# A long convolution over 64 channels: the second stage with the filter in the array for all four channels of a turn

## The chip, the cores and the metric

The kernel runs on one core of a Trainium2 chip. The metric is the device time of one execution in microseconds (us). A core has a matrix engine (TensorE, PE in the profile; PEld are its weight loads), a vector engine (VectorE, DVE), a scalar engine (ScalarE, ACT), GpSimd (POOL) and SyncE (SP), which here issues every DMA. The engines run side by side and wait for each other through semaphores. On TensorE a matmul has one operand that is loaded into the array and stays there (128 x 128), and one that moves through it, of up to 512 columns here; the product goes to PSUM, from where ACT and DVE read it.

## The reference, cut to what matters

`x` holds 4 images of 64 channels, each 256 x 256. Each channel is convolved, causally in both directions, with a filter that is the product of a column filter and a row filter, and `x` times a bias per channel is added:

```
hx = _implicit_filter(z, Xw1, ...)          # three layers of sines and a decay, 256 taps per channel
hy = _implicit_filter(z, Yw1, ...)
k = jnp.einsum('ijk,imk->ijmk', hx, hy)[0]  # 256 x 256 filter per channel, of rank one
k = jnp.transpose(k, (2, 0, 1))
k_f = jnp.fft.rfft2(k, s=(512, 512)) / 512
u_f = jnp.fft.rfft2(x, s=(512, 512))
y = jnp.fft.irfft2(u_f * k_f, s=(512, 512))[..., :256, :256]
out = y + x * bias[:, None, None]
```

Since the filter is of rank one, the convolution is two one-dimensional ones, each a product with a triangular matrix that holds the 256 taps, shifted by one from row to row.

## The kernel before

At first the two filter networks are computed (some 15 us), their taps are written reversed to a table in HBM (`filters_reversed`), and for every channel a shifted copy of them is loaded into `t_stage` (256 KB: 128 partitions, each one tap further, of both filters). ACT and DVE split it into `t_hi` and `t_lo`, two parts of lower precision; `t_raw` is a copy of its second half.

The rest is a loop of 16 turns (`ITERS`) of 4 channels (`TURN`). A channel has two pairs of images, so that a turn has 8 pairs, numbered q = 0 to 7 (`PAIRS`); channel q // 2 of the turn is of the kind `KINDS[q // 2]`, "D" for data or "T" for turned. For each pair:

- ACT and DVE split the first half of its rows, `x_raw`, into `x_hi` and `x_lo` (`split_x`, lines 302 and 391).
- PE, first stage (`stage1`): x is in the array and the filter moves through it. For each of 2 images and 2 halves of the columns there is one `product` (lines 223 to 226): three matmuls of 256 columns on the hi and lo parts, and one of 128 columns on the raw second half of the rows. The result `psz` has x's columns on its partitions. It is the same for both kinds.
- ACT and DVE take `psz` out and split it into `z_hi` and `z_lo` (lines 310 to 313, 400, 404). For "D" only the first half of z is split, and read backwards; the second half is copied whole to `z_raw`. For "T" all of z is split.
- PE, second stage: for "D" (`stage2_data`) z is in the array, again by four `product` calls, 16 matmuls. The result `psy` lies as x does. For "T" (`stage2_filter`) the filter is in the array and both images of z move through it, 512 columns a matmul. Of the four blocks of the triangular matrix one is zero, so there are three blocks of three matmuls, nine (lines 261 to 263). The result is turned, x's columns on the partitions.
- DVE adds x times the bias (`finish_y`): for "D" from `x_raw` (line 417), for "T" from `x_side`, a second copy of x that the host has laid out turned and reversed (line 421). The host turns such channels back at the end.
- SP stores the output (512 KB, line 154), loads x of the same pair for the next turn (512 KB, line 143), and for "T" the side copy (512 KB, line 149). At every second pair it loads a channel's filter for the next turn (line 158).

Each engine's order is written out by hand. PE does the first stage of pair q + 1 and then the second of pair q. ACT and DVE do, in iteration q: the filter's split (q even), `split_x` of pair q + 2, the taking out of z of pair q + 1, and DVE then `finish_y` of pair q. PSUM and the split x and z have two places, used in turn; `x_raw`, `x_side`, `y_out` and the filters have one for every pair or channel of a turn, so loads are asked for most of a turn ahead. All DMAs go through SP's one queue. Before turn 0 SP loads, in this order: x of pairs 0 to 3, the filters of four channels, x of pairs 4 to 7, and the side copies.

The second stage of the two kinds, and what DVE waits for ahead of an output:

```
for ic in range(2):                                    # "D", for each image a
    r = slice(ic * P, ic * P + P)
    mm = product(psy[:, s, a, ic, :], z_hi[:, s, 0, a, r], z_lo[:, s, 0, a, r],
                 z_raw[:, s, a, r], c, 1)

pe.matmul(ps, hi, z_hi[:, s, k, :, :], start=start, stop=False)     # "T", for each block
pe.matmul(ps, lo, z_hi[:, s, k, :, :], start=False, stop=False)
return pe.matmul(ps, hi, z_lo[:, s, k, :, :], start=False, stop=stop)

dve.wait_ge(y_stored[q], 16 * (i + 1))                              # finish_y
if KINDS[q // 2] == "T":
    dve.wait_ge(side_landed[side_slot(q)], 16 * (i + 1))
```

Of the kernel before, what the change touches and what calls it, by code (L numbers as in the profile page):

```python
# [27 lines left out]

KINDS = "DTTT"
TURN = len(KINDS)
PAIRS = 2 * TURN

# [8 lines left out]
def backwards(ap):  # L43
    step, count = ap.ap[-1]
    return bass.AP(ap.tensor, ap.offset + step * (count - 1), [*ap.ap[:-1], [-step, count]])


def build_program(nc, x, xt, networks, bias, decay, out, E, ORDER, S):
# [3 lines left out]
    GROW = S + P  # L52
    TURNED = [c for c in range(TURN) if KINDS[c] == "T"]

    grev = nc.dram_tensor("filters_reversed", (P, GROW), F32, kind="Internal").ap()

    with ExitStack() as ctx:
# [75 lines left out]
        def side_slot(q):  # L133
            return 2 * TURNED.index(q // 2) + q % 2
# [66 lines left out]
        def _(pe):  # L201
# [26 lines left out]
            def stage1(i, pair, first=False):  # L228
                q = pair % PAIRS
                s, c = q % 2, q // 2  # L230
                pe.wait_ge(x_split, PAIRS * i + pair + 1)
                if first:
                    pe.wait_ge(first_split, 1)
                elif q % 2 == 0:
                    pe.wait_ge(t_split, TURN * i + pair // 2 + 1)
                    pe.wait_ge(t_raw_done, TURN * i + pair // 2 + 1)
                for a in range(2):
                    for jc in range(2):
                        j = slice(jc * P, jc * P + P)
                        mm = product(psz[:, s, a, jc, :], x_hi[:, s, a, j], x_lo[:, s, a, j],  # L240
                                     x_raw[:, q, a, 1, j], c, 0)
                    mm.then_inc(z_product, 1)

            def stage2_data(i, q):
                s, c = q % 2, q // 2
                for a in range(2):
                    pe.wait_ge(z_lo_done, 2 * PAIRS * i + 2 * q + a + 1)
                    for ic in range(2):
# [3 lines that stand above are left out]
                    mm.then_inc(y_product, 1)  # L252
# [20 lines left out]
            def iteration(i, last):  # L273
                for q in range(PAIRS):
                    if not last or q + 1 < PAIRS:
                        stage1(i, q + 1)
                    if KINDS[q // 2] == "D":
                        stage2_data(i, q)
# [8 lines left out]
        def _(act):  # L287
# [16 lines left out]
            def evacuate(i, pair):  # L304
                q = pair % PAIRS
                s = q % 2
                for a in range(2):
                    act.wait_ge(z_product, 2 * PAIRS * i + 2 * pair + a + 1)
                    if KINDS[q // 2] == "D":
                        nc.scalar.copy(z_raw[:, s, a, :], backwards(psz[:, s, a, 1, :]))  # L310
# [28 lines left out]
        def _(dve):  # L339
# [54 lines left out]
            def split_z(i, pair):  # L394
                q = pair % PAIRS
                s = q % 2
                for a in range(2):
                    dve.wait_ge(z_hi_done, 2 * PAIRS * i + 2 * pair + a + 1)
                    if KINDS[q // 2] == "D":
                        nc.vector.tensor_tensor(z_lo[:, s, 0, a, :], backwards(psz[:, s, a, 0, :]),  # L400
# [7 lines left out]
            def finish_y(i, q):  # L408
                s = q % 2
                scale = bias_bc[:, bass.ds(TURN * i + q // 2, 1)]  # L410
                dve.wait_ge(y_stored[q], 16 * (i + 1))
                if KINDS[q // 2] == "T":
                    dve.wait_ge(side_landed[side_slot(q)], 16 * (i + 1))
# [88 lines left out]
```

## Time and profile before

| | |
|---|---|
| time, median of 3 runs | 597.12 us (597.02 to 597.23) |
| the profiled execution, its own time | 596.99 us |
| its span, first to last instruction | 595.2 us |
| busy: PE, DVE, ACT | 588.4, 459.8, 276.4 us |
| bytes moved by DMAs | 202.09 MB, 340 GB/s over the span |
| one turn on PE | 35.64 us |

The busy share of PE counts the time in which any matmul is under way; matmuls overlap, so the sum of their single times is more than the span. To see what one step takes, read its start and the next one's in the timeline. The busy share of the DMA engines is the sum of the packets' times over 16 engines. A DMA's time to landing runs from its issue on SP to its semaphore's last step, so it has the time in the queue in it.

### The profile page before, as it was taken

The numbers are of one execution on the slowest core, as the hardware profiler recorded it, in microseconds if no ns is written. First come the engines' busy times: TensorE is split into PE (matmuls) and PEld (weight loads), VectorE is DVE, ScalarE is ACT, GpSimd is POOL, SyncE is SP. The second block draws the span as 40 slices with busy tenths as digits, with TensorE's granted clock in tenths as the row PEclk, the third lists the DMA queues.
The fourth block names the chain that finished last, engine by engine and source line by source line (L and its number), as shares of the span: only waits on it lengthen the run. The fifth ranks groups of instructions, "written<-read, shape, count | busy, mean of one in ns | idle before, by whom it ended". The sixth has DMA issues, their size and how long they took to land.

```text
span 595.2 us, 12550 instructions
## 1 busy us (share of the span) xinstructions
PE 588.4 (99%) x4153; PEld 540.8 (91%) x4153; DVE 459.8 (77%) x745; ACT 276.4 (46%) x585; POOL 0.2 (0%) x4
## 2 busy tenths in 40 slices
PE   8999999999999999999999999999999999999997
PEld 3799999999999999999999999999999999999996
DVE  5487787877878787787877878787787877778785
ACT  2454454454454454454454454454454454454441
POOL 0000000000000000000000000000000000000000
PEclk9999999999999999999999999999999999999999
DMA  4899999999999999999999999999999999999933
GB/s 170 256 394 405 390 331 388 336 348 345 357 379 308 390 342 347 371 319 372 345 368 349 350 380 302 394 333 348 375 329 386 340 357 341 354 378 298 406 159 143
DMA packets 68697, 202.09 MB, mean 340 GB/s; under 512 B 6864, under 2 KB 23504, under 8 KB 68688
## 3 DMA queue, kind: packets, MB, share of 16 engines
q1 hardware_dynamic: 68688, 201.98, 94.4%
q8 instruction: 5, 0.08, 0.1%
q14 instruction: 4, 0.03, 0.0%
HBM read 134.65 MB, written 67.31 MB: 339 GB/s over the span
## 4 chain that ended last, share of the span: by engine, by line
PE 97%; DVE 1%; DMA 1%; ACT 0%; issue 0%; DVEq 0%
PE psz L226 19%; PE psy L261 11%; PE psy L263 11%; PE psy L262 11%; PE psz L223 10%; PE psz L225 10%; PE psz L224 10%; PE psy L226 5%; PE psy L223 3%; PE psy L225 3%; PE psy L224 3%; PE psy L204 1%; DMA t_stage<-filters_reversed 1%; PE psz L217 0%; DMA filters_reversed<-grow 0%; DVE angle L352 0%
## 5 line engine op out<-in xcount | busy, mean ns | idle before, releaser
L313 ACT CAST z_hi<-psz 128x512 fp32r<-128x512 f32 x192 | 112.7, 587 | 227.9 <-PE psz L226 227.9
L226 PE MATMUL psz<-t_raw,x_raw 128*128 128x128 f32 x1024 | 196.5, 273 | 0.0
L404 DVE TENSOR_TENSOR z_lo<-psz,z_hi 128x512 fp32r<-128x512 f32 x192 | 132.5, 690 | 62.4 <-ACT z_hi L313 62.4
L223 PE MATMUL psz<-t_hi,x_hi 128*128 128x256 f32 x512 | 178.3, 348 | 0.5 <-DVE t_lo L429 0.5
L226 PEld LDWEIGHTS psz<-t_raw,x_raw 128*128 128x128 f32 x1024 | 158.7, 191 | 0.0
L421 DVE SCALAR_TENSOR_TENSOR y_out<-x_side,bias_bc,psy 128x512 f32<-128x512 f32 x192 | 142.7, 743 | 14.3 <-PE psy L263 5.2
L225 PE MATMUL psz<-t_hi,x_lo 128*128 128x256 f32 x512 | 144.9, 283 | 0.0
L224 PE MATMUL psz<-t_lo,x_hi 128*128 128x256 f32 x512 | 144.1, 281 | 0.0
L261 PE MATMUL psy<-z_hi,t_hi 128*128 128x512 f32 x288 | 121.5, 422 | 0.0
L263 PE MATMUL psy<-z_lo,t_hi 128*128 128x512 f32 x288 | 113.1, 393 | 0.0
L262 PE MATMUL psy<-z_hi,t_lo 128*128 128x512 f32 x288 | 112.5, 391 | 0.0
L223 PEld LDWEIGHTS psz<-t_hi,x_hi 128*128 128x128 f32 x512 | 97.5, 190 | 4.6 <-issue 0.9
L224 PEld LDWEIGHTS psz<-t_lo,x_hi 128*128 128x128 f32 x512 | 97.9, 191 | 3.8
L225 PEld LDWEIGHTS psz<-t_hi,x_lo 128*128 128x128 f32 x512 | 96.1, 188 | 0.0
L391 DVE TENSOR_TENSOR x_lo<-x_raw,x_hi 128x512 fp32r<-128x512 f32 x128 | 87.6, 685 | 0.1
L302 ACT CAST x_hi<-x_raw 128x512 fp32r<-128x512 f32 x128 | 79.8, 624 | 0.0
L263 PEld LDWEIGHTS psy<-z_lo,t_hi 128*128 128x128 f32 x288 | 54.0, 188 | 12.8
L262 PEld LDWEIGHTS psy<-z_hi,t_lo 128*128 128x128 f32 x288 | 54.5, 189 | 8.5
L261 PEld LDWEIGHTS psy<-z_hi,t_hi 128*128 128x128 f32 x288 | 54.3, 189 | 8.2
L417 DVE SCALAR_TENSOR_TENSOR y_out<-x_raw,bias_bc,psy 128x512 f32<-128x512 f32 x64 | 47.8, 747 | 12.9 <-PE psy L226 12.7
L310 ACT COPY z_raw<-psz 128x256 f32<-128x256 f32 x64 | 23.9, 373 | 67.6 <-PE psz L226 67.6
L400 DVE TENSOR_TENSOR z_lo<-psz,z_hi 128x256 fp32r<-128x256 f32 x64 | 27.1, 424 | 31.4 <-ACT z_hi L311 31.3
(39 smaller groups left out, 454.0 us busy)
## 6 DMA issues: line engine op xcount, KB each, us to landing
x_raw<-x_dram SPq DMA_DIRECT2D x128, 512.0 KB, 6.9
out_dram<-y_out SPq DMA_DIRECT2D x128, 512.0 KB, 6.1
x_side<-x_turned_dram SPq DMA_DIRECT2D x96, 512.0 KB, 7.7
t_stage<-filters_reversed SPq DMA_DIRECT2D x63, 256.0 KB, 7.7
nets<-networks SPq DMA_DIRECT2D x1, 258.0 KB, 2.6
t_stage<-filters_reversed SPq DMA_DIRECT2D x2, 128.0 KB, 3.7
filters_reversed<-grow SPq DMA_DIRECT2D x1, 192.0 KB, 1.9
decay_sb<-decay SPq DMA_DIRECT2D x1, 128.0 KB, 2.4
```

Source lines behind the costliest of these rows:

```text
L223: pe.matmul(ps, hi, t_hi[:, c, f, :], start=True, stop=False)
L224: pe.matmul(ps, hi, t_lo[:, c, f, :], start=False, stop=False)
L225: pe.matmul(ps, lo, t_hi[:, c, f, :], start=False, stop=False)
L226: return pe.matmul(ps[:, 0:H], raw, t_raw[:, c, f, :], start=False, stop=True)
L261: pe.matmul(ps, hi, z_hi[:, s, k, :, :], start=start, stop=False)
L262: pe.matmul(ps, lo, z_hi[:, s, k, :, :], start=False, stop=False)
L263: return pe.matmul(ps, hi, z_lo[:, s, k, :, :], start=False, stop=stop)
L302: nc.scalar.copy(x_hi[:, q % 2, :, :], x_raw[:, q, :, 0, :]).then_inc(x_hi_done, 1)
L313: nc.scalar.copy(z_hi[:, s, :, a, :], psz[:, s, a, :, :]).then_inc(z_hi_done, 1)
L391: nc.vector.tensor_tensor(x_lo[:, q % 2, :, :], x_raw[:, q, :, 0, :], x_hi[:, q % 2, :, :].bitcast(F32), ALU.subtract).then_inc(x_split, 1)
L404: nc.vector.tensor_tensor(z_lo[:, s, :, a, :], psz[:, s, a, :, :], z_hi[:, s, :, a, :].bitcast(F32), ALU.subtract).then_inc(z_lo_done, 1)
L421: nc.vector.scalar_tensor_tensor(out=y_out[:, q, a, :, :], in0=x_side[:, side_slot(q), a, :, :], scalar=scale, in1=psy[:, s, a, :, :], op0 ...
```

## The change

The kind of a turn's first channel is changed from "D" to "T". So all 64 channels take the second stage with the filter in the array, `stage2_data` and the "D" branches are not used any more, and the turned copy of x is laid out and loaded for all channels: `x_side` has 8 places instead of 6, 128 side loads instead of 96.

```
-KINDS = "DTTT"
+KINDS = "TTTT"
```

On PE, the second stage of pair 0 in the loop, before and then with the change (`psy` is the second stage's result; a product is four rows):

```order
L247 ISA
L223 MATMUL psy<-t_hi,z_hi 128x256
L224 MATMUL psy<-t_lo,z_hi 128x256
L225 MATMUL psy<-t_hi,z_lo 128x256
L226 MATMUL psy<-t_raw,z_raw 128x128
```

```order
L257 ISA
L261 MATMUL psy<-z_hi,t_hi 128x512
L262 MATMUL psy<-z_hi,t_lo 128x512
L263 MATMUL psy<-z_lo,t_hi 128x512
L261 MATMUL psy<-z_hi,t_hi 128x512
L262 MATMUL psy<-z_hi,t_lo 128x512
L263 MATMUL psy<-z_lo,t_hi 128x512
L261 MATMUL psy<-z_hi,t_hi 128x512
L262 MATMUL psy<-z_hi,t_lo 128x512
L263 MATMUL psy<-z_lo,t_hi 128x512
```

The four rows of before stand there four times, in two groups that wait for one image each; the nine stand there once, behind one wait for both.

On DVE, the output of pair 0 in the loop and the split of x for pair 3 behind it, before and then with the change (in brackets the semaphores that a row waits for):

```order
L415 REGISTER_ALU [waits y_stored0]
L417 ISA [waits y_product]
L417 SCALAR_TENSOR_TENSOR y_out<-x_raw,bias_bc,psy 128x512
L415 REGISTER_ALU
L417 SCALAR_TENSOR_TENSOR y_out<-x_raw,bias_bc,psy 128x512 [waits y_product]
L390 REGISTER_ALU
L391 TENSOR_TENSOR x_lo<-x_raw,x_hi 128x512 [waits x_hi_done]
```

```order
L415 REGISTER_ALU [waits side_landed0,y_stored0]
L421 ISA [waits y_product]
L421 SCALAR_TENSOR_TENSOR y_out<-x_side,bias_bc,psy 128x512
L415 REGISTER_ALU
L421 SCALAR_TENSOR_TENSOR y_out<-x_side,bias_bc,psy 128x512 [waits y_product]
L390 REGISTER_ALU
L391 TENSOR_TENSOR x_lo<-x_raw,x_hi 128x512 [waits x_hi_done]
```

The output of pair 0 now also waits for the landing of a side load, and the split of x stands behind that wait.

On SP, the last loads ahead of the loop and the first of it, before and then with the change:

```order
L143 DMA x_raw<-x_dram 128x1024 x4
L149 DMA x_side<-x_turned_dram 128x1024 x6
L194 UNCONDITIONAL_BRANCH
L194 ISA
L158 ISA [waits t_raw_done,t_split]
L158 DMA t_stage<-filters_reversed 128x2x256
```

```order
L143 DMA x_raw<-x_dram 128x1024 x4
L149 DMA x_side<-x_turned_dram 128x1024 x8
L194 UNCONDITIONAL_BRANCH
L194 ISA
L158 ISA [waits t_raw_done,t_split]
L158 DMA t_stage<-filters_reversed 128x2x256
```

The first side load keeps its place behind x of pairs 4 to 7, and is now that of pair 0 instead of pair 2; two more follow behind the sixth.

## Rows read from the trace of the kernel before

**Rows 1.** The page: busy time of each engine, share of the span, instructions.

```profile
PE 588.4 (99%) x4153; PEld 540.8 (91%) x4153; DVE 459.8 (77%) x745; ACT 276.4 (46%) x585; POOL 0.2 (0%) x4
```

**Rows 2.** The page: the chain that ended last, by engine.

```profile
PE 97%; DVE 1%; DMA 1%; ACT 0%; issue 0%; DVEq 0%
```

**Rows 3.** Waits: engine, line, releaser: us in total, times, longest us.

```profile
SPq L154 <- DVE y_out L421: 220.9, 96, 4.0
...
ACT t_hi L318 <- DMA t_stage<-filters_reversed: 5.3, 1, 5.3
...
PE psz L223 <- DVE t_lo L429: 0.5, 1, 0.5
```

**Rows 4.** Timeline of PE: start us, us, engine, line; where stages begin.

```profile
303.93 0.28 PE L223 MATMUL psz<-t_hi,x_hi 128*128 128x256 f32 x1
...
308.32 0.28 PE L223 MATMUL psz<-t_hi,x_hi 128*128 128x256 f32 x1
...
310.56 0.36 PE L223 MATMUL psy<-t_hi,z_hi 128*128 128x256 f32 x1
...
312.88 0.36 PE L223 MATMUL psz<-t_hi,x_hi 128*128 128x256 f32 x1
...
326.39 0.28 PE L223 MATMUL psz<-t_hi,x_hi 128*128 128x256 f32 x1
...
339.57 0.28 PE L223 MATMUL psz<-t_hi,x_hi 128*128 128x256 f32 x1
```

**Rows 5.** Windows, a turned and a data pair: us, engines' busy time, PEclk, DMA.

```profile
299.54:303.93 4.39, 4.39 (x31) 4.01 (x29) 3.89 (x7) 1.74 (x4) 0.00 (x0) 1.00 0.99 339
310.56:315.20 4.64, 4.64 (x44) 4.64 (x42) 3.04 (x6) 1.75 (x4) 0.00 (x0) 1.00 1.02 412
```

**Rows 6.** Timeline and DMA issues: turn 0's first loads, PE stages, two DVE pieces.

```profile
23.65 4.12 SPq L149 DMA_DIRECT2D x_side<-x_turned_dram  x6
...
x_side<-x_turned_dram SPq DMA_DIRECT2D x1, 512.0 KB, 9.3
...
25.40 0.36 PE L223 MATMUL psy<-t_hi,z_hi 128*128 128x256 f32 x1
...
32.36 0.36 PE L223 MATMUL psz<-t_hi,x_hi 128*128 128x256 f32 x1
...
303.28 1.60 DVE L421 SCALAR_TENSOR_TENSOR y_out<-x_side,bias_bc,psy 128x512 f32<-128x512 f32 x2
...
304.80 0.69 DVE L391 TENSOR_TENSOR x_lo<-x_raw,x_hi 128x512 fp32r<-128x512 f32 x1
```

**Rows 7.** Windows at the end (PEclk is third from last), timeline of PE.

```profile
592.00:593.50 1.50, 0.00 (x0) 0.00 (x0) 0.09 (x1) 0.00 (x0) 0.00 (x0) 1.00 0.51 205
593.50:595.20 1.70, 0.00 (x0) 0.00 (x0) 0.00 (x0) 0.00 (x0) 0.00 (x0) 0.51 0.42 169
...
590.91 0.39 PE L263 MATMUL psy<-z_lo,t_hi 128*128 128x512 f32 x1
...
1.19 2.31 PE L204 MATMUL psy<-idle 128*128 128x512 bf16 x5 [1.19 <-DVE idle L340]
...
7.48 1.90 PE L204 MATMUL psy<-idle 128*128 128x512 bf16 x8
```

**Rows 8.** The page: DMA issues of the loop: count, KB each, us to landing.

```profile
x_side<-x_turned_dram SPq DMA_DIRECT2D x96, 512.0 KB, 7.7
t_stage<-filters_reversed SPq DMA_DIRECT2D x63, 256.0 KB, 7.7
```

**Rows 9.** Windows, two long stretches; the last two columns: DMA share, GB/s.

```profile
28.00:72.00 44.00, 44.00 (x321) 41.42 (x320) 34.95 (x55) 21.30 (x44) 0.00 (x0) 1.00 1.02 400
109.00:250.00 141.00, 141.00 (x1007) 131.91 (x1007) 111.33 (x175) 68.35 (x144) 0.00 (x0) 1.00 1.00 353
```

**Rows 10.** One load of x and its use; loads of x from 28 to 72 us.

```profile
278.97 0.33 SPq L143 DMA_DIRECT2D x_raw<-x_dram  x1
...
298.97 0.62 ACT L302 CAST x_hi<-x_raw 128x512 fp32r<-128x512 f32 x1
...
x_raw<-x_dram SPq DMA_DIRECT2D x10, 512.0 KB, 9.5
```

## The prediction

> **What bounds the kernel now.** I read the page first, then the chain of work that ended last, then TensorE's (PE's) timeline, the waits, and the DMA views. PE is busy 99% of the span and the chain lies on it for 97% [rows 1, 2]: to save time is to save PE time. In the list of waits PE's last is 0.5 us before its first first stage, and none comes in the turns. Of the waits for DMAs only that for the very first filter counts, 5.3 us on ACT; SP waits for DVE's finished outputs, 220.9 us in 96 turned pairs, so it has time for more issues [rows 3].
>
> The kernel makes 16 turns of 4 channels, 2 pairs of images each. On PE every pair is one first stage and one second stage, without a gap. In rows 4 a "data" pair's second stage runs from 310.56 to 312.88, 2.32 us. A whole turn is 339.57 - 303.93 = 35.64 us. Three turned pairs in a row run from 326.39 to 339.57, 4.393 us a pair. Eight such pairs would be 35.14 us.
>
> **The change, part by part.**
>
> *Second stage on PE.* 16 products of a data pair become 9 matmuls of 512 columns, for 2 of 8 pairs in each turn. By rows 4 a turn falls from 35.64 to 35.14 us, 0.50 us. All of that is on the path, for PE has no idle time to hide it. Over turns 1 to 15: 15 x 0.50 = **-7.5 us**. Turn 0 is costed by itself below.
>
> *DVE and ACT.* DVE splits twice as much z and ACT's four short copies become two long ones. A turned pair takes DVE 3.89 of 4.39 us and a data pair 3.04 of 4.64; ACT has 1.74 and 1.75 us [rows 5]. Six pairs in a row already run at the turned rate with PE never waiting, so I cost this at nothing. PE's own 4.39 us covers it, and 0.50 us a pair is left on DVE. Without that cover all 0.85 us more of DVE would count, 27 us over 32 pairs.
>
> *The first wait.* This is the one new wait that I expect to show. The first turn loads four x pairs, x's second half, then the turned copies ("side" loads), now from pair 0 on. DVE's finish of pair 0 now waits for the first side load. Behind that wait in DVE's order stands the split of x for pair 3, for which PE's first stage of pair 3 waits. Before, the first side load was issued at 23.65 us and landed 9.3 us later, at 32.95; nothing ahead of it in the queue changes [rows 6]. PE's second stage of pair 0 began at 25.40 and first stage of pair 3 at 32.36 [rows 6]. With turned pairs PE would run 2.16 (second stage) + 2.23 (first) + 2.16 = 6.55 us from 25.40, to 31.95, and then wait. (2.23 is 308.32 to 310.56, 2.16 the rest of 4.393 [rows 4].) DVE, released at 32.95, finishes pair 0 in 1.52 us, the time from the start of two such finishes to the next split (303.28 to 304.80), and splits x in 0.69: 35.16, with the hand-over 35.2 [rows 6]. PE idles some 3.2 us, and first stage of pair 3 begins 35.2 - 32.36 = **+2.84 us** later than before. The later side loads leave one after another and are needed 4.39 us apart, so I expect one such wait. DVE comes out of it with no lead, but gains 0.50 us a pair. Bounds: 0 (side load early) and 5 us (a second, shorter wait behind).
>
> *TensorE's clock after that wait.* The granted clock of before is full in the stretch to 593.5 and half (0.51) behind it, while the last matmul began at 590.91 and took 0.39 us: it fell some 2.2 us after PE stopped [rows 7]. PE's new idle stretch is longer, 3.2 us, so I take it to fall, to the lower of its two levels (1.2 of 2.4 GHz). What it costs to come back, the start of this trace bounds: the first matmuls at 1.19 us took 2.31 us for five, 0.46 each, and those from 7.48 on 1.90 for eight, 0.24 each [rows 7]. So at most 6.3 us of matmuls ran at half pace, a loss of at most 3.15 us. At least it is 0 (the clock doesn't fall). No row is nearer to either end; I take the middle, **+1.6 us**.
>
> *DMA.* A turn moves 24 x 512 KB + 4 x 256 KB instead of 22 x 512 + 4 x 256 [rows 8], 13.63 MB instead of 12.58. Within 35.14 us that is 388 GB/s, where before asked for 12.58 / 35.64 = 353. The queue is 1.00 busy at 353 GB/s from 109 to 250 us [rows 9], which reads like a limit. It isn't one: 353 is just what the kernel asks for, and the share, which reaches 1.02 in another stretch, counts packets that overlap and so says little of what is left [rows 9]. From 28 to 72 us, with the backlog of the first loads in the queue and the same share of filter loads, the same engines moved 400 GB/s. 400 is above 388, so I cost the loads at nothing. What hides them is time: the x of a pair is asked for at 278.97 and first used, by ACT, at 298.97, 20.0 us later, and with the queue full a load took 9.5 us (median) to land [rows 10]; 10.5 us are spare. The side load has longer, a whole turn.
>
> The Trainium skill (HBM Reference, Specifications) gives an effective 358 GB/s per core, and says below that a core that streams alone gets more. By 358 a turn would be 38.1 us and the kernel some 33 us longer than forecast. The 400 GB/s of rows 9 speak against it here.
>
> *Sum.* The profiled execution took 596.99 us, 595.2 of span and 1.8 around it. -7.5 + 2.84 + 1.6 = -3.06: 593.9 us. The median of the runs is 0.13 above the profiled one: **594.0 us**.
>
> **The rivals.**
>
> *The DMA queue becomes the bound (slower).* For it: the share of 1.00 and 400 against 388 is a margin of only 3%; the filter loads, small packets from one place, may cost more than they did in the first 72 us. Against: the full queue's 400, and that a queue that never runs dry wastes nothing. The place would be ACT's split of x, some turns in. It decides below 380 GB/s: 10.5 us spare over 15 turns is 0.7 us a turn, 13.63 MB in 35.84 us. At 376, halfway from 353 to 400, a turn is 36.25, +1.11, x 15 = 16.7 less 10.5 = 6.2, so 600 us; at 353 it is 38.6, +3.47, x 15 = 52 less 10.5, so 636 us. Chance 0.14, half of it under 605 us. The page's 358 GB/s lies within this rival and has no chance of its own beyond it: 627 us.
>
> *The first wait doesn't show* (the side load lands before DVE asks): no +2.84, and no fall of the clock; turn 0 saves its 0.5 us too. 597.1 - 8.0 = 589.1 us. Against: nothing in the queue ahead of that load goes away. Chance 0.04.
>
> *The wait spreads:* DVE, which leaves the first wait with no lead, makes PE wait again over some pairs, or the clock falls more than once. By the bound of 5 us for the wait and the whole 3.15 for the clock: 597.1 - 7.5 + 8.15 = 597.8 us. Chance 0.06.
>
> *The change doesn't shorten a turn:* the two pairs keep 35.64 us though their matmuls change, and only the first wait is left: 597.1 + 2.84 = 600 us. The six turned pairs beside them speak against it. Chance 0.02.
>
> **How the numbers follow.** Forecast 0.74, 592.4 (the clock doesn't fall) to 595.6 (it loses 3.15). About 0.2% is what a measurement can tell here: below 595.9 is faster, above 598.3 slower. Faster: forecast and the missing wait, 0.78. The same: most of the spreading wait and a queue that is only just short, 0.07. Slower: most of the queue's rival and the turn that stays, 0.15. The range leaves out the missing wait and the queue above 598: 591.5 to 598.0 us.
>
> **What would show it.** Right: PE's timeline shows first stages 4.39 us apart throughout, one idle stretch of 3.2 us near 32 us with DVE's output of pair 0 released by a side load, the granted clock at half for a few us behind it, and mean DMA of about 390 GB/s with PE never waiting later. Wrong: waits of ACT or DVE for x or side loads after 72 us, or turns longer than 35.2 us, with DMA below 380 GB/s; a second idle stretch of PE in turn 0; or none.

## The result, and the profile after

| | before | changed |
|---|---|---|
| median | 597.15 us | 594.3 us |
| lowest, highest of the runs | 597.02, 597.65 | 592.69, 594.82 |
| profiled execution, its span | 596.99, 595.2 us | 594.82, 593.0 us |

The changed kernel takes 0.9944 of the time of before, with a 95% interval of 0.9933 to 0.9956. 594.0 us had been forecast. The runs of the changed kernel stand in two groups: 592.69 and 593.29 us with a mean granted clock of 1.0, and 594.30, 594.70 and 594.82 with 0.996 to 0.997. The profiled execution is the slowest of the second group.

The page's busy times, against rows 1; then the chain by engine, against rows 2:

```profile
PE 582.2 (98%) x3800; PEld 521.9 (88%) x3801; DVE 474.6 (80%) x745; ACT 272.1 (46%) x521; POOL 0.2 (0%) x4
...
PE 94%; DMA 2%; SPq 1%; DVE 1%; issue 0%; ACT 0%; DVEq 0%
```

PE still makes the time, but DMAs are now 2% of the chain instead of 1%. The waits tell which one is new (engine, line, releaser: us in total, times, longest us):

```profile
DVE y_out L421 <- DMA x_side<-x_turned_dram: 6.8, 1, 6.8
...
PE psz L223 <- DVE x_lo L391: 4.0, 1, 4.0
```

Each stands there once. PE's timeline shows the place (start us, us taken; in brackets the idle time before):

```profile
25.40 0.48 PE L261 MATMUL psy<-z_hi,t_hi 128*128 128x512 f32 x1
...
29.80 0.48 PE L261 MATMUL psy<-z_hi,t_hi 128*128 128x512 f32 x1
...
36.07 0.39 PE L223 MATMUL psz<-t_hi,x_hi 128*128 128x256 f32 x1 [3.96 <-DVE x_lo L391]
...
39.40 0.77 PE L261 MATMUL psy<-z_hi,t_hi 128*128 128x512 f32 x1
...
42.14 0.28 PE L223 MATMUL psz<-t_hi,x_hi 128*128 128x256 f32 x1
```

First stage of pair 3 begins at 36.07 us where it began at 32.36 [rows 6]. It then takes 3.33 us (36.07 to 39.40) and the second stage behind it 2.74, instead of 2.24 and 2.16. DVE's timeline gives the releaser, and the windows the clock (PEclk is third from last):

```profile
34.01 1.41 DVE L421 SCALAR_TENSOR_TENSOR y_out<-x_side,bias_bc,psy 128x512 f32<-128x512 f32 x2 [6.78 <-DMA x_side<-x_turned_dram]
35.33 0.68 DVE L391 TENSOR_TENSOR x_lo<-x_raw,x_hi 128x512 fp32r<-128x512 f32 x1
```

```profile
30.00:37.20 7.20, 3.24 (x19) 2.52 (x18) 3.19 (x6) 1.93 (x4) 0.00 (x0) 1.00 1.03 412
37.20:40.65 3.45, 3.45 (x16) 3.26 (x15) 3.39 (x7) 1.46 (x3) 0.00 (x0) 0.51 1.04 402
40.65:45.00 4.35, 4.35 (x30) 3.95 (x30) 3.23 (x5) 1.18 (x3) 0.00 (x0) 1.00 1.03 421
```

The clock is at its lower level, 1.2 GHz, in the middle row alone: it falls about a microsecond after PE has started again. From turn 1 on every turn is shorter, 35.14 to 35.15 us. One of them in PE's timeline, against rows 4, and the DMA rate of the same long stretch as in rows 9:

```profile
301.33 0.28 PE L223 MATMUL psz<-t_hi,x_hi 128*128 128x256 f32 x1
...
305.72 0.28 PE L223 MATMUL psz<-t_hi,x_hi 128*128 128x256 f32 x1
...
336.47 0.28 PE L223 MATMUL psz<-t_hi,x_hi 128*128 128x256 f32 x1
```

```profile
109.00:250.00 141.00, 141.00 (x933) 128.71 (x933) 117.02 (x177) 67.32 (x129) 0.00 (x0) 1.00 1.02 387
```

336.47 - 301.33 = 35.14 us for eight pairs, with PE busy throughout and 387 GB/s in the queue.

The gain of 0.50 us a turn lies in two places. In the kernel before, the second stage of a data pair took 2.32 us where a turned one takes 2.16, 0.32 us for the two pairs. The first stage right behind it also took longer, 312.88 [rows 4] to this row:

```profile
315.20 0.36 PE L223 MATMUL psy<-t_hi,z_hi 128*128 128x256 f32 x1
```

That is 2.32 us where the first stage behind a turned pair takes 2.24 (308.32 to 310.56), nearly 0.2 us more for two.

### The profile page after: what moved, and what is told of

Its sections match the earlier page's. It is cut to its first block, busy times and chain, and to the rows that moved or that the text cites. A ratio compares the mean times of both kernels' runs of the same rounds, so it can differ in the third digit from the quotient of the medians.

```text
span 593.0 us, 11738 instructions
## 1 busy us (share of the span) xinstructions
PE 582.2 (98%) x3800; PEld 521.9 (88%) x3801; DVE 474.6 (80%) x745; ACT 272.1 (46%) x521; POOL 0.2 (0%) x4
## 4 chain that ended last, share of the span: by engine, by line
PE 94%; DMA 2%; SPq 1%; DVE 1%; issue 0%; ACT 0%; DVEq 0%
PE psz L226 19%; PE psy L261 15%; PE psy L263 15%; PE psy L262 15%; PE psz L225 10%; PE psz L223 10%; PE psz L224 10%; DMA x_side<-x_turned_dram 2%; SPq L143 1%; PE psy L204 1%; PE psz L217 0%; DMA filters_reversed<-grow 0%; DVE angle L352 0%; SPq L158 0%; DVE y_out L421 0%
## 5 line engine op out<-in xcount | busy, mean ns | idle before, releaser
L313 ACT CAST z_hi<-psz 128x512 fp32r<-128x512 f32 x256 | 150.2, 587 | 297.5 <-PE psz L226 297.5
L404 DVE TENSOR_TENSOR z_lo<-psz,z_hi 128x512 fp32r<-128x512 f32 x256 | 176.5, 690 | 82.3 <-ACT z_hi L313 82.2
L421 DVE SCALAR_TENSOR_TENSOR y_out<-x_side,bias_bc,psy 128x512 f32<-128x512 f32 x256 | 190.1, 743 | 21.6 <-DMA x_side<-x_turned_dram 6.8
L261 PE MATMUL psy<-z_hi,t_hi 128*128 128x512 f32 x384 | 162.5, 423 | 0.0
L263 PE MATMUL psy<-z_lo,t_hi 128*128 128x512 f32 x384 | 150.8, 393 | 0.0
L262 PE MATMUL psy<-z_hi,t_lo 128*128 128x512 f32 x384 | 150.1, 391 | 0.0
L262 PEld LDWEIGHTS psy<-z_hi,t_lo 128*128 128x128 f32 x384 | 72.8, 190 | 11.2
L385 DVE TENSOR_TENSOR t_lo<-t_stage,t_hi 128x512 fp32r<-128x512 f32 x63 | 43.2, 686 | 0.0
L296 ACT CAST t_hi<-t_stage 128x512 fp32r<-128x512 f32 x63 | 39.1, 620 | 0.0
L297 ACT COPY t_raw<-t_stage 128x256 f32<-128x256 f32 x63 | 25.7, 407 | 0.0
```

Source lines behind the costliest of these rows:

```text
L313: nc.scalar.copy(z_hi[:, s, :, a, :], psz[:, s, a, :, :]).then_inc(z_hi_done, 1)
L404: nc.vector.tensor_tensor(z_lo[:, s, :, a, :], psz[:, s, a, :, :], z_hi[:, s, :, a, :].bitcast(F32), ALU.subtract).then_inc(z_lo_done, 1)
L421: nc.vector.scalar_tensor_tensor(out=y_out[:, q, a, :, :], in0=x_side[:, side_slot(q), a, :, :], scalar=scale, in1=psy[:, s, a, :, :], op0 ...
```

## The experiments

The theory has three parts: 0.50 us a turn from PE, a price at the start for one wait, and DMAs that stay hidden. The experiments take them one at a time.

### The side loads in time (e1_side_early)

```
-            for q in range(PAIRS // 2):
+            for q in range(PAIRS // 2 - 1):
                 load_x(0, q)
+            load_side(0, 0)
...
-            for q in range(PAIRS // 2, PAIRS):
+            for q in range(PAIRS // 2 - 1, PAIRS):
                 load_x(0, q)
-            for q in range(PAIRS):
-                if q // 2 in TURNED:
-                    load_side(0, q)
+                load_side(0, q - 2)
+            for q in range(PAIRS - 2, PAIRS):
+                load_side(0, q)
```

> The changed kernel with its first loads in another order: the side load of pair 0 takes the place of x of pair 3 ahead of the filters, and behind the filters x of pair q and the side copy of pair q - 2 take turns. Nothing else differs. Theory (the change gains 0.50 us a turn and gives part of it back in one wait for the first side load and in the clock that falls behind it): PE has no idle stretch near 32 us, the granted clock stays full in every run, 589.1 us, some 5 us below the changed kernel. Rival (the loss is not this wait, but spread over the turns, by DVE or the DMA queue): 593 to 594.5 us, as the changed kernel.

Measured: 589.44 us (589.12 to 590.11), 0.9869 of before, interval 0.9854 to 0.9884; clock 0.999 or 1.0 in all runs. DVE goes from its split of z (L405) to the output of pair 0 (L422) without a gap:

```profile
26.30 1.28 DVE L405 TENSOR_TENSOR z_lo<-psz,z_hi 128x512 fp32r<-128x512 f32 x2
27.50 1.40 DVE L422 SCALAR_TENSOR_TENSOR y_out<-x_side,bias_bc,psy 128x512 f32<-128x512 f32 x2
```

PE begins the first stage of pair 3 at 32.33 us, without idle time before it:

```profile
32.33 0.28 PE L224 MATMUL psz<-t_hi,x_hi 128*128 128x256 f32 x1
```

So the loss of the changed kernel is the wait at the start with its clock, 4.9 us by the medians, and nothing is lost in the turns. By the two profiled runs it is 594.82 - 589.41 = 5.41 us, and the two parts make just that: 36.07 - 32.33 = 3.74 for the wait and 1.67 for the clock (3.33 - 2.24 and 2.74 - 2.16). This version is faster than both kernels.

### The wait filled with matmuls (e2_wait_filled)

```
+FILL = 13
...
                         stage2_filter(i, q)
+                    if q == 1:
+                        warm_up(fill, psz[:, 1, 0, :, :])
...
+            iteration(0, False, fill=FILL)
-            with pe.Fori(0, ITERS - 1) as i:
+            with pe.Fori(1, ITERS - 1) as i:
```

> The changed kernel with 13 warm-up matmuls (about 2.8 us, on an idle place of PSUM, no result is used) behind PE's second stage of pair 1 in turn 0, where PE waits; turn 0 of PE stands outside the loop for that. The wait itself stays. Theory (the runs of the changed kernel differ by whether the clock fell in that wait): the granted clock is full in all runs and the time 592.5 to 593.3 us, as in the two runs of the changed kernel with a clock of 1.0. Rival (the spread of the runs has another cause, such as the filter loads): runs near 594.5 us remain, with the clock at 1.0.

Measured: 593.02 us (592.34 to 593.30), 0.9926 of before, interval 0.9912 to 0.9939; clock 0.998 to 1.0. PE's timeline where it waited:

```profile
32.04 2.98 PE L205 MATMUL psz<-idle 128*128 128x512 bf16 x13
...
35.60 0.38 PE L224 MATMUL psz<-t_hi,x_hi 128*128 128x256 f32 x1 [0.57 <-DVE x_lo L395]
```

The wait is nearly as it was: PE has no work of its own from 32.04 to 35.60, 3.6 us instead of 4.1 (31.96 to 36.07). But no run is left near 594.5 us. The clock is 1.0 in four runs and 0.998 in one, at 593.30 us; that one is short of the full clock that was expected in all. So the two groups of the changed kernel, 592.99 and 594.70 us in the middle, are the clock: 1.7 us. The version also has turn 0 of PE outside the loop; no run shows that alone.

### The data channel last (e3_data_last)

```
-KINDS = "DTTT"
+KINDS = "TTTD"
```

> The kernel before with its data channel last in the turn instead of first (KINDS TTTD). Pairs 0 and 1 are turned, as in the changed kernel, so the first wait is there, but the turn still has two data pairs. Theory: 597.15 + 2.8 to 4 for the wait, + 1.7 where the clock falls: 600 to 603 us. Rival (the first pairs cost nothing by being turned): 597 us.

Measured: 603.49 us (602.02 to 604.81), 1.0106 of before, interval 1.0089 to 1.0123. The wait is there without any of the gain, as the theory has it, but the median lies 0.5 us above the 600 to 603 us that were given; three of five runs lie above 603. In the profiled run (602.71 us, clock 0.997) PE waits to 36.15:

```profile
32.10 0.39 PE L263 MATMUL psy<-z_lo,t_hi 128*128 128x512 f32 x1
36.15 0.58 PE L223 MATMUL psz<-t_hi,x_hi 128*128 128x256 f32 x1 [3.66 <-DVE x_lo L391]
...
39.77 0.48 PE L261 MATMUL psy<-z_hi,t_hi 128*128 128x512 f32 x1
```

That is 3.8 us later than in rows 6, and the stage takes 3.62 us instead of 2.24, 1.4 us for the clock. The theory's sum left out that turn 0 still has its two data pairs, now behind the wait, for 0.5 us. 3.8 + 1.4 + 0.5 = 5.7, and the profiled run is 602.71 - 596.99 = 5.72 us longer. The three slower runs (603.49 to 604.81) had a clock of 0.994, twice the loss of the other two (0.996 and 0.997); they left no trace of their own, so that the clock was low for longer in them is read from that mean alone.

### The loads alone (e4_loads_alone)

```
+SPARE = {0: 0, 1: 1}
...
+            for q, k in SPARE.items():
+                load_spare(0, q, k)
...
+                        if q in SPARE:
+                            sp.wait_ge(spare_landed[SPARE[q]], 16 * (i + 1))
+                            load_spare(i + 1, q, SPARE[q])
```

> The kernel before with two more loads of 512 KB a turn into a buffer that nobody reads, at pairs 0 and 1, where the changed kernel has its added side loads: the added traffic alone, 13.63 MB a turn. Theory (the added loads hide): 597.1 us, DMA some 382 GB/s in the turns. Rival (the queue was at its limit at 353 GB/s): 13.63 MB at 353 is 38.6 us a turn, about 630 us.

Measured: 597.41 us (597.16 to 598.00), 1.0003 of before, interval 0.9994 to 1.0012. The last column of the windows is the rate of the queue:

```profile
109.00:250.00 141.00, 141.00 (x1011) 132.06 (x1010) 111.47 (x175) 67.52 (x143) 0.00 (x0) 1.00 1.02 398
250.00:560.00 310.00, 310.00 (x2197) 289.31 (x2196) 245.48 (x383) 148.36 (x313) 0.00 (x0) 1.00 1.02 382
```

The added loads cost nothing that shows: the 0.3 us are within the interval. 353 GB/s was what the kernel asked for, not what the queue could give.

### Two more loads a turn (e5_two_more)

The version with the side loads in time, with the lines of the last diff added and `SPARE = {1: 0, 5: 1}`.

> The version with the side loads in time (e1_side_early, 589.44 us) with two more loads of 512 KB a turn, at pairs 1 and 5, into a buffer that nobody reads: 14.68 MB a turn, 418 GB/s if a turn stays at 35.14 us. Theory (a full queue moves 400 to 414 GB/s, as the stretches from 28 to 109 us showed, and 10.5 us are spare before a late load is felt): turns of 35.5 to 36.7 us, 15 of them 4.8 to 23.4 us longer, less 10.5: 589 to 602 us, with ACT waiting for x late in the run. Rival (the 388 GB/s that the turns of the changed kernel moved are the queue's limit): 37.8 us a turn, 619 us.

Measured: 592.94 us (592.74 to 593.16), inside the 589 to 602 that were given and 3.5 us over the version without them; the kernel before was 0.2 us higher beside it as well (597.33). The queue's rate in 40 slices from 250 to 500 us, in the kernel before and then in this one:

```profile
GB/s 326 338 303 340 409 359 279 377 377 383 390 328 341 287 416 378 379 311 349 310 364 413 355 282 356 341 372 404 349 341 277 419 364 389 320 342 304 389 411 367
```

```profile
GB/s 414 418 418 412 416 400 414 417 415 419 416 417 416 416 412 418 414 416 418 418 415 417 417 418 417 413 418 416 419 415 416 409 416 401 410 417 419 409 416 415
```

A queue that is always full moves 415 GB/s in the mean. That is above the 400 of rows 9, and far above the rival's 388. When a late load is felt, PE's timeline shows by where turns begin:

```profile
374.74 0.28 PE L241 MATMUL psz<-t_hi,x_hi 128*128 128x256 f32 x1
...
409.90 0.28 PE L241 MATMUL psz<-t_hi,x_hi 128*128 128x256 f32 x1
...
445.84 0.28 PE L241 MATMUL psz<-t_hi,x_hi 128*128 128x256 f32 x1
```

Up to 409.90 us every turn behind turn 0 takes 35.14 to 35.16 us, as without the loads; those behind it take 35.9. Waits and the chain show how:

```profile
ACT x_hi L320 <- DMA x_raw<-x_dram: 128.4, 79, 2.3
...
SPq L163 <- DVE y_out L439: 18.3, 7, 5.4
...
SPq 59%; PE 26%; issue 8%; DMA 4%; DVE 2%; ACT 0%; DVEq 0%
```

ACT waits for x and SP nearly never for DVE (7 times; in rows 3 it is 96 times for the turned pairs alone): SP is held up at issuing, and the chain lies there for 59%.

### Four more loads a turn (e6_four_more)

The same with `SPARE = {1: 0, 3: 1, 5: 2, 7: 3}`.

> The same with four more loads a turn, at pairs 1, 3, 5 and 7: 15.73 MB a turn, 448 GB/s if a turn stays. Both theories have the queue as the bound here; its rate is read off. At 400 to 414 GB/s a turn is 38.0 to 39.3 us, 43 to 63 us more less 10.5: 622 to 642 us. At 388 it is 40.5: 660 us.

Measured: 633.2 us (632.57 to 634.07), 1.0603 of before, interval 1.0585 to 1.0620. The rate doesn't rise any more, and PE is idle for 6% of the stretch, a little in every second pair:

```profile
250.00:560.00 310.00, 291.56 (x1878) 256.40 (x1876) 230.02 (x357) 133.10 (x259) 0.00 (x0) 1.00 1.03 414
...
PE psz L241 <- DVE x_lo L409: 30.1, 56, 0.9
```

The DMA queue is the bound here, at 414 GB/s.

### Two data channels (e7_two_data)

```
-KINDS = "DTTT"
+KINDS = "DDTT"
```

> The kernel before with one more data channel (KINDS DDTT): four of eight pairs of a turn have z in the array, and 20 x 512 KB + 4 x 256 KB are moved. Theory (a data channel costs 0.50 us a turn on PE wherever it stands): 597.12 + 16 x 0.50 = 605.1 us. Rival (the cost is in going from one kind to the other, of which there is still one each way): 597.1 us.

Measured: 604.76 us (604.59 to 604.82), 1.0124 of before, interval 1.0107 to 1.0140. A turn on PE:

```profile
312.32 0.28 PE L223 MATMUL psz<-t_hi,x_hi 128*128 128x256 f32 x1
...
348.44 0.28 PE L223 MATMUL psz<-t_hi,x_hi 128*128 128x256 f32 x1
```

36.12 us, 0.48 above rows 4, for one more data channel. The cost goes with the number of data channels, not with the change from one kind to the other, of which there are as many as before.

## Why the prediction was right

**The second stage.** 35.14 us a turn was forecast from three turned pairs in a row, and 35.14 was measured. The forecast put all of the 0.50 us on the second stage (its "16 products" are 16 matmuls in four products); by its own time that stage gives 0.32, and the first stages behind it the rest. The sum holds because it was read from whole turns. With rows 4 and the two data channels, three points lie on a line: 35.14, 35.64, 36.12 us for none, one and two data channels.

**DVE and ACT.** Costed at nothing, and right: behind turn 0 PE waits for neither, and the version with the side loads in time is at 589.44 us where the whole gain without any loss was to give 589.1.

**The first wait.** The place, the chain (side load, output of pair 0, split of x, first stage of pair 3) and that it comes once were as forecast. The size was 3.7 us in the profiled run instead of 2.84: DVE was released at 34.01 instead of 32.95. SP's issue of the side loads and the time to landing of the first one in the changed kernel:

```profile
23.69 4.30 SPq L149 DMA_DIRECT2D x_side<-x_turned_dram  x8
...
x_side<-x_turned_dram SPq DMA_DIRECT2D x1, 512.0 KB, 10.0
```

So it landed at 33.69, 0.7 us later than before, with nothing new ahead of it: in the traces of this kernel, of the one before and of the versions with the wait filled and with the data channel last, it lands between 32.95 and 33.78. From the landing to DVE's start are another 0.3 us, in all three traces with the wait, which the forecast had at nothing. DVE's two pieces then took 0.2 less than forecast.

**The clock.** It fell, and cost 3.33 - 2.24 + 2.74 - 2.16 = 1.67 us in the profiled run. That this is so near to 1.6 is luck: 1.6 was the middle of two bounds, of which the upper, 3.15, came from matmuls at the start of the trace that ran at half pace while the granted clock of that stretch (0 to 6.43 us) stands at 1.00. The reason given for the fall doesn't carry either. The forecast went by the 2.2 us from PE's stop to the fall in rows 7. In the changed kernel the clock stayed full through the whole 4.0 us of the wait, and for the 3.9 us behind the last matmul; with the data channel last it fell about 3 us after PE's stop, in the wait:

```profile
589.10:593.00 3.90, 0.00 (x0) 0.00 (x0) 0.75 (x1) 0.00 (x0) 0.00 (x0) 1.00 0.56 225
```

```profile
35.50:36.15 0.65, 0.00 (x0) 0.00 (x0) 0.65 (x2) 0.00 (x0) 0.00 (x0) 0.56 0.99 367
```

And it doesn't fall in all runs: two of five kept the full clock, with what must be much the same wait; they left no trace to show it. What decides between them stays open. The forecast's 592.4 without and 594.0 with the fall lie 0.6 and 0.7 us below the two groups, by the size of the first wait.

**The DMAs.** That 388 GB/s would be moved was argued from one stretch of 44 us with a backlog in the queue. The loads alone cost nothing, and the queue's limit, 414 to 415 GB/s, is found by two runs. The margin was wider than the forecast thought, 7% instead of 3%. The rival's rates, 353 GB/s and its middle 376, were no property of the queue. The Trainium skill (HBM Reference, Specifications) gives 358 GB/s per core, and some 425 GB/s, bounded by its DMA engines, for a core that streams alone. The runs do not bear out the first for this kernel, which moved 387, and the 415 of a full queue is 2% below the second; what bounds it there no run shows.

**The sum.** For the profiled run: 15 x 0.50 = 7.5 gained, 3.7 and 1.7 given back, so 2.1 us net; 596.99 less 594.82 is 2.17. The forecast had 3.06 net; the difference is the first wait's size. The median, 594.30, came out nearer to the forecast than the profiled run (594.0 and 593.9 were given) because two of the five runs lost nothing to the clock; that is luck too.

One step of the DMA part was not tested by the change itself: a late load was to eat up a spare 10.5 us before PE feels it. With two more loads a turn it does so: the turns keep their length up to 409.90 us. If every turn had taken the 35.92 us of those behind it, 15 of them would have cost 11.6 us; 3.5 were measured, so some 8 us were hidden, by this estimate. But the spare isn't used up in the queue, as the forecast had it when it took the time to landing from 20.0 us: that time stays at 13 to 14 us, and the rest is waited for on SP, at the issue.

## What to carry to other kernels

Where six of eight steps of a loop already run the way that is wanted for all, the price of the other two can be read from a row of the same loop, to a hundredth of a microsecond, if whole turns are compared: a part of the price can lie in the step behind. What can't be read there is the first turn, where a load that used to have time becomes the first to be needed. A changed first consumer wants its load moved as well: here that was worth 4.9 us, more than the change itself. And a DMA busy share of 1.00 is no limit so long as nobody waits: look for a stretch with a backlog, and take its rate.

## What the runs showed of the hardware that was not expected

- The same queue is busy 1.00 to 1.03 at 353, 387 and 415 GB/s. In the kernel before its rate swings between 277 and 419 GB/s from slice to slice, and with a queue that is always full it stays between 400 and 419. The packet records of the traces, from 250 to 500 us, show where a part of the time goes. The packets of 1 KB, all of them of filter loads, take 91 ns in the mean in the kernel before and 47 with two more loads a turn; the median is 46 in both. What lies above the median adds up to 20.4 us on each DMA engine in the kernel before, against 0.3, and for the packets of 4 KB to 7.4 against 0.8. So the busy share also counts time in which a packet takes longer than usual. Why these packets take longer in a queue that runs low stays open; no run took that apart.
- A full queue shows a time to landing of 13 to 14 us and holds SP at the issue: in the run with two more loads a turn a load of x took 13.4 us in the median and 14.6 at most, and its issue on SP 0.91 us in the median, against 0.33 in the changed kernel. It is no sharp limit: one side load of the changed kernel took 15.3 us. The page's DMA issues of the run with two more loads a turn (count, KB, median us to landing):

```profile
x_raw<-x_dram SPq DMA_DIRECT2D x128, 512.0 KB, 13.4
```

- The granted clock can fall after PE has begun to work again: PE started at 36.07 us and the clock fell near 37.2, so the price of that idle stretch was paid behind it. With the data channel last it was already low when PE started at 36.15, and in some runs of the changed kernel it did not fall at all.
